# Router of a mixture-of-experts layer: the gate's high and low weights in one 128-column tile, the two sums joined by the turn of the scores

## Chip, cores and metric

One core of one Trainium2 chip. The metric is the time of one execution on the device, in microseconds, as the median of several executions. Matrix products run on TensorE (PE, with its weight loads as PEld), elementwise work on VectorE (DVE) and ScalarE (ACT), a little on GpSimd (POOL); SyncE (SP) issues the DMAs.

## What is computed

A decoder layer over 2048 tokens (8 sequences of 256) of width 512: causal self-attention, layer norm, an attention over the heads of each token with a second input, layer norm, and a mixture-of-experts feed-forward, layer norm. All in float32. The part that matters here is the head of the feed-forward:

```python
scores = softmax(x @ gate_weight.T, axis=-1)        # 2048 x 64
topk_w, topk_idx = top_k(scores, 6)
w_dense = zeros(T, 64).at[arange(T)[:, None], topk_idx].add(topk_w)
flat = w_dense[:, inv_mapping]                       # 2048 x 8 x 8
scalar = flat.sum(-1)
soft = softmax(where(flat == 0, -1e9, flat), axis=-1)
y = einsum('fth,tf->th', experts(x, soft), scalar) + shared_expert(x)
```

The shared expert (inner width 704) needs no routing; the eight routed experts need `soft` and `scalar`.

## The kernel before

The program has three parts in a row: the self-attention (`attention`), the attention over heads (`cross`) and the feed-forward (`experts`). Each part is a block in which every engine has an instruction stream of its own, in the order in which the code is written; the streams meet at semaphores alone. `after(eng, s, n)` waits for semaphore s to reach n, and does nothing where n is zero or less.

Products keep float32 accuracy by splitting each operand in a high part (rounded to the format `F32R`) and a low part (what the rounding left): `copy` on ScalarE makes the high part, `sub` on VectorE the low one. The usual product is three TensorE multiplications, high by high, high by low and low by high (`three`, L1756 to L1760). The router's gate takes all four combinations, low by low too.

`experts` treats the shared expert as two experts of inner width 352 (e = 0 and 1) and then the eight routed ones (e = 2 to 9). For each expert it passes over four blocks of 512 tokens (tb = 0 to 3). In a block TensorE runs the gate and up projections for three tiles j of 128, 128 and 96 inner columns (24 multiplications of 512 columns each, into the `pair` tiles); ScalarE takes the silu of each (L1444), VectorE multiplies (L1672), both split the result in `HH` and `HL`, and TensorE runs the down projection in four slices of 128 tokens (`y_ps`), which VectorE adds to `xtok` (L1701).

The routing is threaded by hand through the blocks of e = 0 and 1. Each engine has a function `route(e, tb, j)` that places one step of it behind a given tile of a given block. For the four blocks of e = 0 the steps are:

- TensorE, ahead of the block's projections: `logits(tb)` (L1762 to L1773). It multiplies the gate's weights (512 x 64, in 4 chunks of 128 rows, split in the tiles `GH` and `GL`) with the block's tokens (`XH`, `XL`): 4 chunks x 4 combinations, 16 multiplications, summed in partitions 0 to 63 of `qa_ps`.
- ScalarE: `logits_out(tb)` (L1369) copies the sum to the SBUF tile `lgT`, 64 x 512.
- TensorE, ahead of the projections of tile j = 1: `logits_turned(tb)` (L1775) transposes `lgT` in four pieces of 128 tokens into `qd_ps` (128 x 256).
- VectorE, behind tile j = 0: `logits_in(tb)` (L1523) copies the turned scores to `sc`. Maxima, exponentials, the ranking and so on follow in later blocks.

Later steps turn in a similar way. `mapped(h)` (L1798) multiplies eight pieces of the float32 tile `tT` with the float32 tile `sel`, without the rounded format, once for each half h of the tokens. `vals` (L534) in the self-attention is another plain float32 multiplication.

Ahead of block 0, ScalarE splits `GH` from the landed weights `g_raw` (L1419) and VectorE makes `GL` (L1609), which `logits(0)` waits for (`gate_lo`). Behind these both engines split the first expert's weights: `GUH` on ScalarE and `GUL` on VectorE, tile by tile as they land (`gu_split`), then `DWH` and `DWL`. The first projection waits for the first of the `GUL` (`w_gu`). VectorE goes on to `selection()` (L1513 to L1521).

Of the kernel before, what the change touches and what calls it, by code (L numbers as in the profile page):

```python
# [5 lines left out]
ALU = mybir.AluOpType  # L6
ACT = mybir.ActivationFunctionType
F32, F32R = mybir.dt.float32, mybir.dt.float32r
AX_X = mybir.AxisListType.X

P = 128
# [3 lines left out]
KC = D // P  # L15
TB = 512
# [4 lines left out]
E = F * K8  # L21
# [15 lines left out]
def after(eng, s, count):  # L37

    if not (isinstance(count, int) and count <= 0):
        eng.wait_ge(s, count)  # L40
# [1088 lines left out]
def experts(nc, A, landing, ident, x2T, xtok, scal, soft_f, soft_hl):  # L1129


    F32, F32R = mybir.dt.float32, mybir.dt.float32r
    with ExitStack() as ctx:
        def sb(name, shape, dt=F32):
            return ctx.enter_context(nc.sbuf_tensor(name, shape, dt))

        def sem(name):
            return ctx.enter_context(nc.semaphore(name))
# [14 lines left out]
        XH, XL = sb("XH", [P, KC, TB], F32R), sb("XL", [P, KC, TB], F32R)  # L1153
# [11 lines left out]
        with ExitStack() as router:  # L1165
            def rt(name, shape, dt=F32):
                return router.enter_context(nc.sbuf_tensor(name, shape, dt))

            GH, GL, g_raw = rt("GH", [P, KC, E], F32R), rt("GL", [P, KC, E], F32R), rt("g_raw", [P, KC, E])
            inv_i, inv_f, neg, sel = rt("inv_i", [E, E], mybir.dt.int32), rt("inv_f", [E, E]), rt("neg", [E, E]), rt("sel", [E, E])  # L1170
            row_i, row = rt("row_i", [E, 1], mybir.dt.int32), rt("row", [E, 1])
            sc = rt("sc", [P, 2, HN, E])
            ex = rt("ex", [P, 2, HN, E])
            ext, rest = rt("ext", [P, HN, E + 2]), rt("rest", [P, HN, E + 2])
            top, col, col2 = rt("top", [P, HN, 8]), rt("col", [P, HN, F]), rt("col2", [P, HN, F])
            lgT, tT = rt("lgT", [E, TB]), rt("tT", [E, 2, TB])
            soft_h, soft_l = rt("soft_h", [E, 2, TB], F32R), rt("soft_l", [E, 2, TB], F32R)
        QBH, QBL = sb("QBH", [P, 2, I], F32R), sb("QBL", [P, 2, I], F32R)
        QD = sb("QD", [P, NI, 2 * KR], F32R)
# [6 lines left out]
        qa_ps = ctx.enter_context(nc.psum_tensor("qa_ps", [P, TB], F32))  # L1186
        qd_ps = ctx.enter_context(nc.psum_tensor("qd_ps", [P, TB], F32))
# [18 lines left out]
        l_gate, l_inv, gate_hi, gate_lo = (sem(n) for n in ("l_gate", "l_inv", "gate_hi", "gate_lo"))  # L1206
        lg_done, lg_rdy, tok_done, tok_rdy = (sem("g_" + n) for n in ("lg_done", "lg_rdy", "tok_done", "tok_rdy"))
# [147 lines left out]
        def _(act):  # L1355
            copy = lambda out, src: nc.scalar.activation(out, src, ACT.Copy)  # L1356

            def gu_split(e, j):
                act.wait_ge(l_gu[j], 16 * (e + 1))
                after(act, gu_done, NI * NB * (e - 1) + NI * (NB - 1) + j + 1)  # L1360
                copy(GUH[j][:], gu_raw[j][:]).then_inc(gu_hi, 1)

            def dw_split(e):
                act.wait_ge(l_dw, 32 * (e + 1))
                after(act, y_done, NB * 4 * e)
                copy(DWH[:, 0:NI - 1, :], dw_raw[:, 0:NI - 1, :])
                copy(DWH[0:ITILES[-1], NI - 1, :], dw_raw[0:ITILES[-1], NI - 1, :]).then_inc(dw_hi, 1)

            def logits_out(tb):  # L1369
                act.wait_ge(lg_done, tb + 1)  # L1370
                after(act, tok_done, tb)
                copy(lgT[:], qa_ps[0:E, :]).then_inc(lg_rdy, 1)

            def score_exps(h):
                act.wait_ge(ex_rdy, h + 1)
# [40 lines left out]
            for k in range(KC):  # L1416
                copy(XH[:, k, :], x2T[:, k, 0:TB]).then_inc(xh_rdy, 1)
            act.wait_ge(l_gate, 16)
            copy(GH[:], g_raw[:]).then_inc(gate_hi, 1)  # L1419
            gu_split(0, 0), gu_split(0, 1), gu_split(0, 2), dw_split(0)  # L1420

            def body(e, routed, nxt):
                f = e - 2
                for tb in range(NB):
# [14 lines left out]
                    if not routed and e == 0:  # L1439
                        logits_out(tb)  # L1440
# [52 lines left out]
        def _(dve):  # L1493
            sub = lambda out, a, b: nc.vector.tensor_tensor(out, a, b, ALU.subtract)  # L1494

            def gu_split(e, j):
                dve.wait_ge(gu_hi, NI * e + j + 1)
                sub(GUL[j][:], gu_raw[j][:], GUH[j][:].bitcast(F32)).then_inc(w_gu, 1)

            def dw_split(e):  # L1500
                dve.wait_ge(dw_hi, e + 1)
                sub(DWL[:, 0:NI - 1, :], dw_raw[:, 0:NI - 1, :], DWH[:, 0:NI - 1, :].bitcast(F32))
                M = ITILES[-1]
                sub(DWL[0:M, NI - 1, :], dw_raw[0:M, NI - 1, :], DWH[0:M, NI - 1, :].bitcast(F32)).then_inc(w_dw, 1)
# [101 lines left out]
                dve.wait_ge(xh_rdy, k + 1)  # L1606
                sub(XL[:, k, :], x2T[:, k, 0:TB], XH[:, k, :].bitcast(F32)).then_inc(xl_rdy, 1)
            dve.wait_ge(gate_hi, 1)
            sub(GL[:], g_raw[:], GH[:].bitcast(F32)).then_inc(gate_lo, 1)  # L1609
            gu_split(0, 0), gu_split(0, 1), gu_split(0, 2), dw_split(0)  # L1610
            selection()

# [140 lines left out]
        def _(pe):  # L1753
            mm = nc.tensor.matmul
# [7 lines left out]
            def logits(tb):  # L1762

                if tb == 0:
                    pe.wait_ge(gate_lo, 1)
                elif tb < NB - 1:
                    pe.wait_ge(lg_rdy, tb)
                else:
                    pe.wait_ge(wdT_rdy, 2)
                for k in range(KC):  # L1770
                    for n, (w, x) in enumerate(((GH, XH), (GH, XL), (GL, XH), (GL, XL))):
                        last = mm(qa_ps[0:E, :], w[:, k, :], x[:, k, :], start=(k == 0 and n == 0), stop=(k == KC - 1 and n == 3))  # L1772
                last.then_inc(lg_done, 1)  # L1773

            def logits_turned(tb):  # L1775
                pe.wait_ge(lg_rdy, tb + 1)
                after(pe, tok_rdy, tb)
                for i in range(4):
                    last = nc.tensor.transpose(qd_ps[:, i * E:(i + 1) * E], lgT[:, i * P:(i + 1) * P], ident[0:E, 0:E])
                last.then_inc(tok_done, 1)  # L1780

            def turned(h, b, done):
# [36 lines left out]
            def route(e, tb, j):  # L1819

                it = e * NB + tb
                if it < NB and j == 1:
                    logits_turned(tb)
                if (it, j) in ((2, 3), (5, 3)):
                    picked_turned(it // 4, 0)
                if (it, j) in ((2, 4), (5, 4)):
                    picked_turned(it // 4, 1)
                if (it, j) == (3, 2):
                    mapped(0)
                if (it, j) in ((4, 2), (4, 3)):  # L1830
                    soft_turned(0, j - 2)
                if (it, j) == (6, 1):
                    mapped(1)
                if (it, j) in ((7, 1), (7, 2)):
                    soft_turned(1, j - 1)
# [9 lines left out]
            def body(e, routed, nxt):  # L1845
                f = e - 2
                for tb in range(NB):
# [14 lines left out]
                    if not routed and e == 0:  # L1862
                        logits(tb)
# [104 lines left out]
def program(nc, A):  # L1968

    with ExitStack() as ctx:  # L1970
        x2T = ctx.enter_context(nc.sbuf_tensor("x2T", [P, KC, T], F32))
        xtok = ctx.enter_context(nc.sbuf_tensor("xtok", [P, NT, D], F32))
        scal = ctx.enter_context(nc.sbuf_tensor("scal", [P, NT, F], F32))
        soft_f = nc.dram_tensor("soft_f", [F, K8, T], F32).ap()
        soft_hl = nc.dram_tensor("soft_hl", [2, F, K8, T], F32).ap()
        splitter = Splitter(nc, ctx)
        ident = ctx.enter_context(nc.sbuf_tensor("ident", [P, P], F32))
        with nc.semaphore("ident_rdy") as ident_rdy, nc.Block() as block:
            @block.gpsimd
            def _(pool):  # L1980
                nc.gpsimd.memset(ident[:], 0.0).then_inc(ident_rdy, 1)
                pool.wait_ge(ident_rdy, 1)
                nc.gpsimd.affine_select(out=ident[:], in_=ident[:], compare_op=ALU.not_equal, fill=1.0,
                                        base=0, pattern=[[-1, P]], channel_multiplier=1)
        with ExitStack() as passage:
            way = Passage(nc, passage)
            with nc.sbuf_tensor("bo_rows", [P, D], F32) as bo:
                attention(nc, splitter, A, ident, bo, way, x2T, xtok)
            cross(nc, A, ident, way, x2T, xtok)
        landing = Landing(nc, ctx, A)  # L1990
        experts(nc, A, landing, ident, x2T, xtok, scal, soft_f, soft_hl)
# [53 lines left out]
```

## Time and profile before

| | |
|---|---|
| median of 3 runs | 1973.97 us (1970.2 to 1975.01) |
| profiled execution, its own time | 1971.45 us |
| span of its trace | 1969.7 us |
| mean granted TensorE clock | 0.985 |
| TensorE busy | 94% of the span |
| VectorE, ScalarE, GpSimd busy | 58%, 35%, 13% |
| the feed-forward's stretch | from 636 us to the end |

The page lists the busy time of each engine, then the span in 40 slices, the DMA queues, the chain of work that ended last, and the costliest groups of instructions. The trace answers closer questions: one line's or one tile's instructions, a stretch in order of time, the granted clock of a stretch. A row of a timeline gives the start, the length, the engine, the line and the operation, and in brackets how long the engine had been idle and what released it. Multiplications are pipelined: the record of one lasts longer than the step from its start to the next one's start, so a run of them is counted by steps.

### The profile page before, as it was taken

Reading aid. Unit: us, or ns where it says so; the run is one execution under the profiler, and the core shown is the slowest. Engines: PE = TensorE matmul, PEld = TensorE weight load, DVE = VectorE, ACT = ScalarE, POOL = GpSimd, SP = SyncE. Lnnn points to the kernel's source line nnn. Section 1 sums busy time; section 2 is a strip of 40 time slices with the busy share of each in tenths; the row PEclk is TensorE's granted clock in tenths of the full one; section 3 lists DMA queues with packets and bytes.
Section 4 is the critical chain, followed back from the end, with each engine's and each line's share of the span. In section 5 each row is a group of like instructions: output and inputs, shape, how many; then the busy total and the mean of one; then the engine's idle time right before and its main releaser. Section 6 shows DMA issues by size and latency. Waiting matters only on the chain.

```text
span 1969.7 us, 33383 instructions
## 1 busy us (share of the span) xinstructions
PE 1861.0 (94%) x12784; PEld 1487.3 (76%) x12784; DVE 1143.9 (58%) x1852; ACT 688.4 (35%) x1501; POOL 265.1 (13%) x239
## 2 busy tenths in 40 slices
PE   5899998899995999999999999999999999999997
PEld 4777777688884777777877778777778777787776
DVE  4555554667775345564565564664645655646565
ACT  5555665212121234342233232433322323324331
POOL 2333443433342000000000000000000000000000
PEclk9999999899998999999999999999999999999999
DMA  3000101100000203030020030020210300300011
GB/s 139 22 22 32 32 21 43 44 24 11 21 0 19 74 0 83 19 84 23 13 85 13 7 90 6 14 82 6 71 26 13 84 13 6 90 6 13 7 48 43
DMA packets 38911, 71.51 MB, mean 36 GB/s; under 512 B 7232, under 2 KB 15552, under 8 KB 38080
## 3 DMA queue, kind: packets, MB, share of 16 engines
q1 hardware_dynamic: 38848, 70.63, 11.7%
q8 instruction: 44, 0.72, 0.2%
q14 instruction: 19, 0.16, 0.0%
HBM read 64.85 MB, written 5.77 MB: 36 GB/s over the span
## 4 chain that ended last, share of the span: by engine, by line
PE 58%; DVE 6%; issue 2%; ACT 1%; DVEq 0%; POOLq 0%; POOL 0%
PE pair L1758 10%; PE pair L1760 10%; PE pair L1759 10%; PE y_ps L1758 3%; PE y_ps L1760 3%; PE y_ps L1759 3%; PE pair L1880 2%; PE pair L1881 2%; PE qa_ps L1758 2%; PE qa_ps L1760 2%; PE qa_ps L1759 2%; PE qd_ps L1934 1%; PE qd_ps L1935 1%; PE qa_ps L1772 1%; PE qd_ps L1758 1%
## 5 line engine op out<-in xcount | busy, mean ns | idle before, releaser
L1758 PE MATMUL pair<-XH,GUH 128*128 128x512 f32 (+1 forms) x960 | 376.2, 392 | 0.0
L1760 PE MATMUL pair<-XH,GUL 128*128 128x512 f32 (+1 forms) x960 | 375.3, 391 | 0.0
L1759 PE MATMUL pair<-XL,GUH 128*128 128x512 f32 (+1 forms) x960 | 374.6, 390 | 0.0
L1672 DVE TENSOR_TENSOR h<-pair,sg 128x512 f32<-128x512 f32 (+1 forms) x120 | 82.8, 690 | 381.9 <-ACT sg L1444 381.8
L1444 ACT ACTIVATE sg<-pair 128x512 f32<-128x512 f32 (+1 forms) x120 | 71.6, 597 | 501.1 <-PE pair L1881 406.4
L1760 PEld LDWEIGHTS pair<-XH,GUL 128*128 128x128 f32 (+1 forms) x960 | 171.7, 179 | 47.9
L1759 PEld LDWEIGHTS pair<-XL,GUH 128*128 128x128 f32 (+1 forms) x960 | 171.9, 179 | 47.0
L1758 PEld LDWEIGHTS pair<-XH,GUH 128*128 128x128 f32 (+1 forms) x960 | 171.6, 179 | 46.9
L1346 POOL TENSOR_TENSOR qb_raw<-qb_raw,qb_scale 128x704 f32<-128x704 f32 x8 | 13.7, 1711 | 1039.5 <-DMA qb_scale<-in_gu_scale 1039.5
L1494 DVE TENSOR_TENSOR HL<-h,HH 128x512 fp32r<-128x512 f32 (+1 forms) x120 | 83.0, 691 | 83.7 <-ACT HH L1356 83.7
L305 ACT ACTIVATE p<-front_ps,nm 128x128 f32<-128x128 f32 (+1 forms) x256 | 103.8, 428 | 78.6 <-DVE nm L396 78.6
L1758 PE MATMUL y_ps<-DWH,HH 128*128 128x512 f32 (+1 forms) x288 | 114.9, 399 | 4.7 <-DVE xtok L1701 4.1
L1760 PE MATMUL y_ps<-DWH,HL 128*128 128x512 f32 (+1 forms) x288 | 113.0, 392 | 0.0
L1759 PE MATMUL y_ps<-DWL,HH 128*128 128x512 f32 (+1 forms) x288 | 112.8, 392 | 0.0
L1356 ACT ACTIVATE HH<-h 128x512 fp32r<-128x512 f32 (+1 forms) x120 | 75.8, 632 | 98.8 <-DVE h L1672 98.8
L1356 ACT ACTIVATE G<-low 64x512 fp32r<-64x512 f32 x32 | 20.2, 632 | 216.9 <-DVE low L1646 216.9
L1494 DVE TENSOR_TENSOR XL<-xe,XH 128x512 fp32r<-128x512 f32 x128 | 82.5, 686 | 1.2
L1356 ACT ACTIVATE XH<-xe 128x512 fp32r<-128x512 f32 x128 | 70.0, 617 | 4.5 <-DVE xe L1666 4.5
L1758 PEld LDWEIGHTS y_ps<-DWH,HH 128*128 128x128 f32 (+1 forms) x288 | 54.2, 188 | 22.6 <-DVE xtok L1701 7.9
L396 DVE TENSOR_REDUCE nm<-front_ps 128x2 f32<-128x512 f32 (+1 forms) x96 | 62.3, 682 | 8.7 <-PE front_ps L549 7.3
L1760 PEld LDWEIGHTS y_ps<-DWH,HL 128*128 128x128 f32 (+1 forms) x288 | 54.1, 188 | 12.3
L1759 PEld LDWEIGHTS y_ps<-DWL,HH 128*128 128x128 f32 (+1 forms) x288 | 54.3, 189 | 11.3
(314 smaller groups left out, 4074.9 us busy)
## 6 DMA issues: line engine op xcount, KB each, us to landing
gu_raw<-in_gu SPq DMA_DIRECT2D x20, 512.0 KB, 4.2
wrep<-soft_f SPq DMA_DIRECT2D x64, 128.0 KB
dw_raw<-in_dw SPq DMA_DIRECT2D x10, 512.0 KB, 3.9
xT_raw<-in_xT SPq DMA_DIRECT2D x8, 512.0 KB, 3.8
x_raw<-in_x SPq DMA_DIRECT2D x8, 512.0 KB, 3.5
out<-xtok SPq DMA_DIRECT2D x4, 1024.0 KB, 4.2
gu_raw<-in_gu SPq DMA_DIRECT2D x10, 384.0 KB, 3.1
c_raw<-in_cT SPq DMA_DIRECT2D x7, 512.0 KB, 3.9
```

Source lines behind the costliest of these rows:

```text
L305: done = nc.scalar.activation(probs[:, u, kv, :], s_ps[unit][:, at:at + keys], ACT.Exp, bias=nm[:, u, n:n + 1], accum_out=sums[:, u, n:n + 1])
L396: nc.vector.tensor_reduce(nm[:, u, at:at + heads], s_ps[unit][:].rearrange("p (v s) -> p v s", v=heads), AX_X, ALU.max, negate=True).then_ ...
L1356: copy = lambda out, src: nc.scalar.activation(out, src, ACT.Copy)
L1444: nc.scalar.activation(sg[0:M, b, :], pair[b][0][0:M, :], ACT.Silu).then_inc(silu_rdy, 1)
L1494: sub = lambda out, a, b: nc.vector.tensor_tensor(out, a, b, ALU.subtract)
L1672: nc.vector.tensor_tensor(h[0:M, b, :], pair[b][1][0:M, :], sg[0:M, b, :], ALU.mult).then_inc(h_rdy, 1)
L1758: mm(out, wh, xh, start=first, stop=False)
L1759: mm(out, wh, xl, start=False, stop=False)
L1760: return mm(out, wl, xh, start=False, stop=last)
L1772: last = mm(qa_ps[0:E, :], w[:, k, :], x[:, k, :], start=(k == 0 and n == 0), stop=(k == KC - 1 and n == 3))
L1880: mm(pair[b][c][0:M, :], QBH[:, c, cols], S2[:], start=False, stop=False)
L1881: last = mm(pair[b][c][0:M, :], QBL[:, c, cols], S2[:], start=False, stop=True)
```

## The change

The tiles `GH` and `GL` become the two halves of one tile `GHL` of 128 columns. `logits` then needs two multiplications for each chunk (`GHL` with `XH`, `GHL` with `XL`) in place of four. Their sums stand in all 128 partitions of `qa_ps`: the 64 of the high weights above the 64 of the low ones. `lgT` is copied with 128 partitions. `logits_turned` no longer transposes: it multiplies each piece of `lgT` (128 x 128, as weights) by the new tile `both`, two 64 x 64 identities one above the other, so that the turn and the sum of the two halves are one operation. `both` is made by VectorE from two slices of `ident`, right behind the low half of `GHL`; the first turn waits for it.

```diff
--- before.py
+++ after.py
@@ -1166,14 +1166,14 @@
             def rt(name, shape, dt=F32):
                 return router.enter_context(nc.sbuf_tensor(name, shape, dt))
 
-            GH, GL, g_raw = rt("GH", [P, KC, E], F32R), rt("GL", [P, KC, E], F32R), rt("g_raw", [P, KC, E])
+            GHL, g_raw = rt("GHL", [P, KC, 2 * E], F32R), rt("g_raw", [P, KC, E])
             inv_i, inv_f, neg, sel = rt("inv_i", [E, E], mybir.dt.int32), rt("inv_f", [E, E]), rt("neg", [E, E]), rt("sel", [E, E])
             row_i, row = rt("row_i", [E, 1], mybir.dt.int32), rt("row", [E, 1])
             sc = rt("sc", [P, 2, HN, E])
             ex = rt("ex", [P, 2, HN, E])
             ext, rest = rt("ext", [P, HN, E + 2]), rt("rest", [P, HN, E + 2])
             top, col, col2 = rt("top", [P, HN, 8]), rt("col", [P, HN, F]), rt("col2", [P, HN, F])
-            lgT, tT = rt("lgT", [E, TB]), rt("tT", [E, 2, TB])
+            lgT, tT, both = rt("lgT", [P, TB]), rt("tT", [E, 2, TB]), rt("both", [P, E])
             soft_h, soft_l = rt("soft_h", [E, 2, TB], F32R), rt("soft_l", [E, 2, TB], F32R)
         QBH, QBL = sb("QBH", [P, 2, I], F32R), sb("QBL", [P, 2, I], F32R)
         QD = sb("QD", [P, NI, 2 * KR], F32R)
@@ -1369,7 +1369,7 @@
             def logits_out(tb):
                 act.wait_ge(lg_done, tb + 1)
                 after(act, tok_done, tb)
-                copy(lgT[:], qa_ps[0:E, :]).then_inc(lg_rdy, 1)
+                copy(lgT[:], qa_ps[:]).then_inc(lg_rdy, 1)
 
             def score_exps(h):
                 act.wait_ge(ex_rdy, h + 1)
@@ -1416,7 +1416,7 @@
             for k in range(KC):
                 copy(XH[:, k, :], x2T[:, k, 0:TB]).then_inc(xh_rdy, 1)
             act.wait_ge(l_gate, 16)
-            copy(GH[:], g_raw[:]).then_inc(gate_hi, 1)
+            copy(GHL[:, :, 0:E], g_raw[:]).then_inc(gate_hi, 1)
             gu_split(0, 0), gu_split(0, 1), gu_split(0, 2), dw_split(0)
 
             def body(e, routed, nxt):
@@ -1606,7 +1606,8 @@
                 dve.wait_ge(xh_rdy, k + 1)
                 sub(XL[:, k, :], x2T[:, k, 0:TB], XH[:, k, :].bitcast(F32)).then_inc(xl_rdy, 1)
             dve.wait_ge(gate_hi, 1)
-            sub(GL[:], g_raw[:], GH[:].bitcast(F32)).then_inc(gate_lo, 1)
+            sub(GHL[:, :, E:2 * E], g_raw[:], GHL[:, :, 0:E].bitcast(F32)).then_inc(gate_lo, 1)
+            nc.vector.tensor_tensor(both[:], ident[:, 0:E], ident[:, E:2 * E], ALU.add).then_inc(gate_lo, 1)
             gu_split(0, 0), gu_split(0, 1), gu_split(0, 2), dw_split(0)
             selection()
 
@@ -1768,15 +1769,18 @@
                 else:
                     pe.wait_ge(wdT_rdy, 2)
                 for k in range(KC):
-                    for n, (w, x) in enumerate(((GH, XH), (GH, XL), (GL, XH), (GL, XL))):
-                        last = mm(qa_ps[0:E, :], w[:, k, :], x[:, k, :], start=(k == 0 and n == 0), stop=(k == KC - 1 and n == 3))
+                    for x in (XH, XL):
+                        last = mm(qa_ps[:], GHL[:, k, :], x[:, k, :], start=k == 0 and x is XH, stop=k == KC - 1 and x is XL)
                 last.then_inc(lg_done, 1)
 
             def logits_turned(tb):
                 pe.wait_ge(lg_rdy, tb + 1)
                 after(pe, tok_rdy, tb)
+                if tb == 0:
+                    pe.wait_ge(gate_lo, 2)
+
                 for i in range(4):
-                    last = nc.tensor.transpose(qd_ps[:, i * E:(i + 1) * E], lgT[:, i * P:(i + 1) * P], ident[0:E, 0:E])
+                    last = mm(qd_ps[:, i * E:(i + 1) * E], lgT[:, i * P:(i + 1) * P], both[:], start=True, stop=True)
                 last.then_inc(tok_done, 1)
 
             def turned(h, b, done):
```

TensorE's stream at the head of block 0, where `qa_ps` takes the scores of the gate, `XH` and `XL` are the tokens' split halves and `pair` begins the projections. The last chunk before:

```order
L1772 MATMUL qa_ps<-XH,GH 64x512
L1772 MATMUL qa_ps<-XL,GH 64x512
L1772 MATMUL qa_ps<-XH,GL 64x512
L1772 MATMUL qa_ps<-XL,GL 64x512
L1758 MATMUL pair<-XH,GUH 128x512
```

And with the change:

```order
L1773 MATMUL qa_ps<-XH,GHL 128x512
L1773 MATMUL qa_ps<-XL,GHL 128x512
L1759 MATMUL pair<-XH,GUH 128x512
L1760 MATMUL pair<-XL,GUH 128x512
L1761 MATMUL pair<-XH,GUL 128x512
```

The rows of a chunk come four times in each of the four blocks, so 16 rows of 64 partitions have become 8 of 128, and the projections follow 8 rows sooner.

TensorE's stream between the projections of tiles j = 0 and j = 1 of block 0, where `qd_ps` takes the turned scores. Before:

```order
L1760 MATMUL pair<-XH,GUL 128x512
L1779 MATMUL qd_ps<-ident,lgT 128x64 x4
L1758 MATMUL pair<-XH,GUH 128x512
L1759 MATMUL pair<-XL,GUH 128x512
L1760 MATMUL pair<-XH,GUL 128x512
```

And with the change:

```order
L1761 MATMUL pair<-XH,GUL 128x512
L1783 MATMUL qd_ps<-both,lgT 128x64 x4
L1759 MATMUL pair<-XH,GUH 128x512
L1760 MATMUL pair<-XL,GUH 128x512
L1761 MATMUL pair<-XH,GUL 128x512
```

The turn keeps its place and its four pieces; what changes is the tile that multiplies and the kind of operation (a transposition before, a float32 multiplication now).

VectorE's stream ahead of block 0, the difference of the two:

```order
 L1494 TENSOR_TENSOR XL<-x2T,XH 128x512 x4
-L1494 TENSOR_TENSOR GL<-g_raw,GH 128x256
+L1494 TENSOR_TENSOR GHL<-g_raw,GHL 128x4x64
+L1610 TENSOR_TENSOR both<-ident 128x64
 L1494 TENSOR_TENSOR GUL<-gu_raw,GUH 128x1024 x2
 L1494 TENSOR_TENSOR GUL<-gu_raw,GUH 128x768
```

One instruction is added between the gate's low half and the first split of the expert weights.

## Rows read from the trace of the kernel before

**Rows 1.** Page, parts 1 and 4: the whole span.

```profile
span 1969.7 us, 33383 instructions
PE 1861.0 (94%) x12784; PEld 1487.3 (76%) x12784; DVE 1143.9 (58%) x1852; ACT 688.4 (35%) x1501; POOL 265.1 (13%) x239
...
PE 58%; DVE 6%; issue 2%; ACT 1%; DVEq 0%; POOLq 0%; POOL 0%
```

**Rows 2.** Chain in order of time, 630 to 800 us: start us, us, what.

```profile
639.91 6.58 PE qa_ps L1772 x16
...
672.53 3.70 PE qa_ps L1772 x16
...
676.24 0.24 PE pair L1758
...
732.59 3.70 PE qa_ps L1772 x16
...
741.75 0.39 PE qd_ps L1779 x4
...
747.78 1.93 PE qd_ps L1806 x16
```

**Rows 3.** Line L1772's instructions: duration ns min/median/max, first and last start us, forms.

```profile
L1772 PE MATMUL qa_ps<-XH,GH x16: 390/398/657, 639.9 to 735.2; 128*64 128x512 f32 x16
```

**Rows 4.** Lines L1779 and L1806's instructions; timeline, L534.

```profile
L1779 PE MATMUL qd_ps<-ident,lgT x16: 221/223/273, 651.9 to 741.9; 64*128 64x64 f32 x16
...
L1806 PEld LDWEIGHTS qd_ps<-sel,tT x32: 183/188/188, 747.7 to 824.9; 64*128 64x128 f32 x32
L1806 PE MATMUL qd_ps<-sel,tT x32: 272/272/320, 747.7 to 824.9; 64*128 64x64 f32 x32
...
316.42 1.95 PE L534 MATMUL j_ps<-wv_sb,xT_raw 128*128 128x128 f32 x16
```

**Rows 5.** TensorE by windows: stretch, length, PE busy (x), granted clock, DMA.

```profile
644.00:645.00 1.00, 1.00 (x3) 0.50 0.85 219
645.00:646.00 1.00, 1.00 (x4) 0.60 1.06 337
646.00:647.00 1.00, 1.00 (x6) 1.00 0.93 327
```

**Rows 6.** Timeline, entry of block 0: start us, us, engine line op.

```profile
639.91 0.66 PE L1772 MATMUL qa_ps<-XH,GH 128*64 128x512 f32 x1 [4.64 <-DVE GL L1494]
...
640.36 1.06 ACT L1356 ACTIVATE GUH<-gu_raw 128x1024 fp32r<-128x1024 f32 x1 [1.59 <-DMA gu_raw<-in_gu]
...
641.45 3.48 DVE L1494 TENSOR_TENSOR GUL<-gu_raw,GUH 128x1024 fp32r<-128x1024 f32 x3 [1.69 <-ACT GUH L1356]
...
643.35 0.63 PE L1772 MATMUL qa_ps<-XH,GH 128*64 128x512 f32 x1
...
645.87 0.39 PE L1772 MATMUL qa_ps<-XH,GL 128*64 128x512 f32 x1
...
647.97 1.28 ACT L1444 ACT_TABLE_LOAD   x1
...
650.32 0.07 DVE L1521 MEMSET ext<- 128x16 f32 x1
...
651.99 0.60 ACT L1444 ACTIVATE sg<-pair 128x512 f32<-128x512 f32 x1 [2.73 <-PE pair L1760]
```

**Rows 7.** Line L1519, a small VectorE sum; tile gu_raw, time to landing.

```profile
L1519 DVE TENSOR_TENSOR inv_f<-inv_f,neg x1: 216/216/216, 649.7 to 649.7; 64x64 f32<-64x64 f32 x1
...
DMA to landing us min/median/max: 3.0/3.7/5.5
```

**Rows 8.** Timelines of ScalarE and VectorE, block 3.

```profile
736.33 0.59 ACT L1356 ACTIVATE lgT<-qa_ps 64x512 f32<-64x512 f32 x1 [5.20 <-PE qa_ps L1772]
...
742.42 0.69 DVE L1672 TENSOR_TENSOR h<-pair,sg 128x512 f32<-128x512 f32 x1 [9.10 <-ACT sg L1444]
```

## The prediction

> **What bounds the kernel now.** I read the page first: TensorE is busy for 94% of the span, and the chain that ended last runs mostly through it [rows 1]. What leaves TensorE's stream shortens the run, if it lies on that chain and if no other engine then sets the pace. So I took the chain in order of time around the router. The gate's 16 multiplications stand in it as single pieces, 6.58 us in block 0 and 3.70 us in each of the next three (two of these are shown; the one at 702 us has the same length). The four turns stand in it too, with 0.39 or 0.40 us each, of which one is shown [rows 2]. All that the change touches on TensorE is therefore on the path.
>
> Two views then say what else could take over. ScalarE copies the gate's sum 5 us after its last work, with nothing queued ahead, and VectorE stands idle for 9.10 us before its first product of block 3, waiting for ScalarE's silu, which waits for TensorE [rows 8]; blocks 1 and 2 show the same idle time there. In blocks 1 to 3 the other engines thus follow TensorE, and an earlier gate moves the whole block forward. Block 0 is different: it begins with loads, splits and a slow clock, and I treat it by itself.
>
> **Part 1: eight multiplications fewer in each block.** In blocks 1 to 3 a step of the gate is 3.70 / 16 = 0.231 us. The record of one such multiplication is longer (median 398 ns [rows 3]), but they overlap, so the step counts. The new multiplications fill 128 partitions where the old ones filled 64. The projections already fill 128, and a step of theirs is 0.23 to 0.24 us in the same chain [rows 2]; the wider weights cost nothing. Eight steps less are 8 x 0.231 = 1.85 us in a block.
>
> In block 0 a step takes about 0.43 us at first, because the granted clock is at the lower of its two levels, 1.2 GHz, and changes to 2.4 GHz near 645.8 us: the second from 645 to 646 shows 0.60, the one before 0.50, the one behind 1.00 [rows 5]. Fourteen of the 16 multiplications start before that (the fifteenth at 645.87 [rows 6]). With the change TensorE has the same work to begin at the same moment, and the slow stretch is filled by 8 gate multiplications and 6 projections. What drops out is eight steps at the later, full-speed price: again 1.85 us, not the 3.4 us that the slow steps would suggest.
>
> The condition is that the projections can really begin that early. The ninth gate multiplication now starts at 643.35; this becomes the first projection. It needs the first of the three `GUL` splits, which begin at 641.45 and take 3.48 us together [rows 6]; they have 1024, 1024 and 768 elements a partition, so the first takes about 3.48 x 1024 / 2816 = 1.27 us and ends at 642.72. A margin of 0.63 us remains. Further on, the silu's table load ends at 649.25 and `selection()` at 650.39; the first silu would move from 651.99 to about 650.1, so both are out of the way, the latter before VectorE's product needs the engine at 650.7 [rows 6]. The sum over four blocks is 4 x 1.85 = **7.40 us less**.
>
> **Part 2: the turn becomes a float32 multiplication.** The transposition of four pieces takes 0.395 us of the chain. Nothing in this trace is a float32 multiplication of 128 x 128 by 128 x 64, but two are close. `mapped` multiplies 64 x 128 by 64 x 64, 16 times in the program, and the trace has 32 records: two for each. Eight of these multiplications take 1.93 us of the chain [rows 2, 4], 0.241 us each. `vals` uses all 128 rows and 128 columns, and its eight multiplications (16 records) take 1.95 us [rows 4]. So rows and columns in this range change nothing. Four pieces then cost 1.93 / 2 = 0.965 us, which is 0.57 us more than before; for the ends of the range I take 0 (the turn costs no more than a transposition) and the price of the rival below. Four turns: **2.28 us more**.
>
> **Part 3: what is hidden.** `both` is one small VectorE sum, 216 ns by its nearest row, a sum of 64 x 64 [rows 7]. It stands between the low half of the gate and the first `GUL`, where VectorE waits 1.69 us for ScalarE [rows 6], so it costs nothing; without that cover it would cost 0.2 us once. The low half is written in four stretches of 64 instead of 256 in a row: same number of elements, no term. ScalarE's copy of `lgT` has 128 partitions: a silu of 128 x 512 from PSUM takes 0.60 us, the copy of 64 x 512 took 0.59 [rows 6, 8], and TensorE's next need of it is a whole projection tile later. The second wait on `gate_lo` is fulfilled 10 us before TensorE reaches it. No DMA is added, removed or moved.
>
> **The sum.** 7.40 - 2.28 = 5.12 us less. Against the profiled execution's own 1971.45 us that is 1966.3 us. The four executions shown (that one and the three timed) have a mean of 1972.7 and the three timed a median of 1973.97, so I put the change against the mean: **1967.5 us**, 0.26% less. I take 0.3%, 5.9 us, as what a measurement of this kernel can tell from no change. My own forecast lies just inside.
>
> **Rivals.** *A dearer turn.* The price of 0.241 us could be special to `mapped` and `vals`. If a float32 piece costs four times a transposition, a turn takes 4 x 0.395 = 1.58 us, the four cost 4.74 us more, and the net gain is 2.66 us: 1968.8 on the profiled execution's scale, 1970.0 on mine. For it: the shape is new. Against it: two other shapes agree at 0.24 us. The Trainium skill, "FP8 and Floating Point Precision", section "TensorE Precision Notes", says that a true float32 product makes four passes through the array, which speaks for this case. The trace shows two records where that rule counts four passes, and a price of 2.5 transpositions, so I go by the rows.
>
> *Block 0 gives its part back.* The gate's multiplications were also the cover for landing and splitting the first expert weights. The median landing in that tile is 3.7 us and the longest 5.5 [rows 7]; ScalarE began its first split only when the load had landed [rows 6]. A landing 1.8 us later would let TensorE wait 1.8 - 0.63 = 1.2 us, and at worst all 1.85 us are lost: 1969.4 on my scale. Against it: the margin is there in this execution.
>
> *More than the sum.* If the second record of a float32 multiplication hides behind its neighbours, the turn costs no more than before and the gain is 7.40 us: 1965.3. If also the clock rises sooner, each microsecond of that is worth half a microsecond.
>
> *Slower than before.* The mechanism would be pieces that do not overlap: a turn loads new weights for each of its eight records, and if each load and each product runs alone, a record costs 188 + 272 ns [rows 4], the turn 3.68 us, the four 13.1 us more. Less 7.40 that is 5.7 us slower: 1978.4. It decides from 0.28 us a record on ((1.85 + 0.395) / 8); `mapped` and `vals` step at 0.12, so this is unlikely.
>
> **How the numbers follow.** The sum as worked out, give or take a microsecond: 0.62. More than the sum: 0.13. A dearer turn: 0.11. Block 0 gives back: 0.10. Slower: 0.04. The range from 1963 to 1972 takes in all but the last, with 2 us at either end for executions that differ by 4.8 us among themselves. Of the forecast case some four in ten would be measured beyond 5.9 us, of the larger gain four in five, of the others few; together faster 0.38, same 0.58, slower 0.04.
>
> **What would show it.** The gate's line should have 32 multiplications, with chain pieces of about 1.85 us in blocks 1 to 3 and 3.4 us in block 0, and no wait of the first projection for `GUL`. The turn's line should have 32 records of some 0.12 us a step. The distance between the starts of block 1's and block 2's gates should shrink by 1.28 us, and nothing behind block 3 should change its length. I am wrong if the turn's pieces stand apart by more than 0.2 us, if TensorE shows a new wait in block 0, or if the later blocks stretch.

## The result, and the profile after

The changed kernel takes 1966.62 us as the median of 11 runs (1962.84 to 1971.64), the kernel before 1972.93 us, also of 11. The ratio of the means (1967.32 and 1972.67 us) is 0.9973, with a 95% interval of 0.9960 to 0.9986: 0.27% faster, between 2.8 and 7.9 us. The forecast was 0.26%.

The profiled execution has a span of 1961.1 us, 8.6 us less than the one of before, which is more than the 6.31 us between the medians. So two single executions must not be subtracted as they are; the parts below show which of the 8.6 us belong to the change.

The page, span and busy times, to be read beside [rows 1]: 16 matmul records fewer (32 fewer in the gate, 16 more in the turns), one VectorE instruction more, and the same 94% for TensorE.

```profile
span 1961.1 us, 33353 instructions
...
PE 1853.1 (94%) x12768; PEld 1487.1 (76%) x12768; DVE 1142.6 (58%) x1853; ACT 688.3 (35%) x1501; POOL 264.8 (14%) x239
```

The chain in order of time, as in [rows 2] (start, length, what):

```profile
638.36 3.71 PE qa_ps L1773 x8
...
647.54 0.84 PE qd_ps L1783 x8
...
668.42 1.86 PE qa_ps L1773 x8
...
675.75 0.84 PE qd_ps L1783 x8
...
696.62 1.86 PE qa_ps L1773 x8
...
725.43 1.86 PE qa_ps L1773 x8
...
739.12 1.93 PE qd_ps L1810 x16
```

The gate of blocks 1 to 3 is 1.86 us where it was 3.70, the turn 0.84 where it was 0.39 or 0.40. The starts of the gates give the length of whole blocks, waits and all. From block 1's gate to block 2's it is 28.20 us, where it was 29.72 (702.25 - 672.53; the row at 702 us is named in the prediction): 1.52 us less. From block 2's to block 3's it is 28.81 against 30.34, 1.53 less, and from block 3's gate to the mapping 13.69 against 15.19, 1.50 less. The forecast was 1.28 us a block. From the mapping to the end of the span it is 1222.0 us where it was 1221.9: behind block 3 nothing became longer or shorter.

Block 0 is 2.56 us shorter, but part of that is the clock. The second view to read is therefore the granted clock at the entry (stretch, length, PE busy, granted clock, DMA):

```profile
641.00:641.50 0.50, 0.50 (x3) 0.50 1.04 406
641.50:642.00 0.50, 0.50 (x3) 0.61 1.07 414
642.00:642.50 0.50, 0.50 (x4) 1.00 0.67 194
```

It went to full speed near 641.9 us, 3.5 us behind the first gate multiplication; before, 5.9 us lay between the two [rows 5, 6]. The part ahead of the router, which the change does not touch, was 1.55 us shorter as well (first gate multiplication at 638.36, not 639.91). So of the 8.6 us, 1.55 belong to the head, about 1.1 to the clock of block 0 (2.56 less the 1.44 found below at equal clocks), and the remaining 6 to the change.

How TensorE goes through the turn shows where the extra gain lies. Before, in block 3 (timeline of TensorE):

```profile
741.36 0.39 PE L1760 MATMUL pair<-XH,GUL 128*128 128x512 f32 x1
741.68 0.46 PE L1779 MATMUL qd_ps<-ident,lgT 64*128 64x64 f32 x4
742.07 0.50 PE L1758 MATMUL pair<-XH,GUH 128*128 128x512 f32 x1
742.40 0.39 PE L1759 MATMUL pair<-XL,GUH 128*128 128x512 f32 x1
```

After, in block 0:

```profile
647.14 0.40 PE L1761 MATMUL pair<-XH,GUL 128*128 128x512 f32 x1
647.38 1.00 PE L1783 MATMUL qd_ps<-both,lgT 128*128 128x64 f32 x8
648.18 0.48 PE L1759 MATMUL pair<-XH,GUH 128*128 128x512 f32 x1
648.50 0.39 PE L1760 MATMUL pair<-XL,GUH 128*128 128x512 f32 x1
```

From the last projection ahead of the turn to the second one behind it there would be two ordinary steps of 0.23 us without a turn. Before it is 1.04 us, so the turn lengthens the stream by 0.58; after it is 1.36, so by 0.90. The difference is 0.32 us, where the prediction had 0.57. Two things make it smaller: the eight records step at 0.84 / 8 = 0.105 us, not at the 0.12 of the mapping, and the first piece starts 0.24 us behind the last projection, where it was 0.32. The weight loads (PEld) show what differs ahead of the first piece; first those of before, block 1, then those of after:

```profile
681.09 0.19 PEld L1760 LDWEIGHTS pair<-XH,GUL 128*128 128x128 f32 x1
681.63 0.33 PEld L1779 LDWEIGHTS qd_ps<-ident,lgT 64*128 64x128 f32 x4 [0.35 <-issue]
```

```profile
675.12 0.19 PEld L1761 LDWEIGHTS pair<-XH,GUL 128*128 128x128 f32 x1
675.35 1.09 PEld L1783 LDWEIGHTS qd_ps<-both,lgT 128*128 128x128 f32 x8
```

The old turn's load of 64 rows begins 0.35 us after the projection's load has ended, and the profile finds no releaser for it ("issue"). The new turn's load of 128 rows follows without a pause.

Last, the entry of block 0, to be read beside [rows 6]:

```profile
637.79 0.42 DVE L1494 TENSOR_TENSOR GHL<-g_raw,GHL 128x256 fp32r<-128x256 f32 x1
638.13 0.22 DVE L1610 TENSOR_TENSOR both<-ident 128x64 f32<-128x64 f32 x1
...
638.36 0.77 PE L1773 MATMUL qa_ps<-XH,GHL 128*128 128x512 f32 x1 [4.65 <-DVE both L1610]
...
639.21 1.06 ACT L1356 ACTIVATE GUH<-gu_raw 128x1024 fp32r<-128x1024 f32 x1 [2.00 <-DMA gu_raw<-in_gu]
...
640.30 3.34 DVE L1494 TENSOR_TENSOR GUL<-gu_raw,GUH 128x1024 fp32r<-128x1024 f32 x3 [1.95 <-ACT GUH L1356]
...
641.48 0.58 PE L1773 MATMUL qa_ps<-XL,GHL 128*128 128x512 f32 x1
...
641.58 0.29 PEld L1759 LDWEIGHTS pair<-XH,GUH 128*128 128x128 f32 x1 [0.19 <-DVE GUL L1494]
...
641.90 0.40 PE L1759 MATMUL pair<-XH,GUH 128*128 128x512 f32 x1
```

The first gate multiplication is put down to `both`, but the code has it wait for the low half alone. It starts 0.15 us after that half is done (637.79 + 0.42 = 638.21), as it did before (0.14 us, 639.77 to 639.91); `both` costs nothing and is merely the last thing on VectorE that ended ahead of it. The margin of the first projection is gone in this execution: its weight load waited 0.19 us for the first `GUL`. The projection itself started 0.42 us after the last gate multiplication, one slow step, so nothing was lost. What came late was the load from memory: ScalarE's first split waited for it and began 0.85 us behind the first gate multiplication, where it was 0.45 [rows 6]. The clock has no part in it, as it rose (641.89) only when all eight gate multiplications had begun.

### The profile page after: what moved, and what is told of

It is laid out like the page before. It is cut to its first block, busy times and chain, and to the rows that moved or that the text cites. A ratio compares the mean times of both kernels' runs of the same rounds, so it can differ in the third digit from the quotient of the medians.

```text
span 1961.1 us, 33353 instructions
## 1 busy us (share of the span) xinstructions
PE 1853.1 (94%) x12768; PEld 1487.1 (76%) x12768; DVE 1142.6 (58%) x1853; ACT 688.3 (35%) x1501; POOL 264.8 (14%) x239
## 4 chain that ended last, share of the span: by engine, by line
PE 58%; DVE 6%; issue 2%; ACT 1%; DVEq 0%; POOLq 0%; POOL 0%
PE pair L1759 10%; PE pair L1761 10%; PE pair L1760 10%; PE y_ps L1759 3%; PE y_ps L1761 3%; PE y_ps L1760 3%; PE pair L1884 2%; PE pair L1885 2%; PE qa_ps L1759 2%; PE qa_ps L1761 2%; PE qa_ps L1760 2%; PE qd_ps L1938 1%; PE qd_ps L1939 1%; PE qd_ps L1759 1%; PE qd_ps L1761 1%
```

## Experiments

The measure in all of them is the distance from block 1's gate to block 2's gate, since it contains one gate, one turn and every wait of a block, at full clock in all executions.

**The wide gate with a transposed turn.** The turn becomes four transpositions of 128 x 128 into the whole of `qd_ps`; VectorE copies one half and then adds the other, in two instructions.

```diff
-                    last = mm(qd_ps[:, i * E:(i + 1) * E], lgT[:, i * P:(i + 1) * P], both[:], start=True, stop=True)
+                    last = nc.tensor.transpose(qd_ps[:, i * P:(i + 1) * P], lgT[:, i * P:(i + 1) * P], ident[:])
...
-                nc.vector.tensor_copy(sc[:, tb // 2, tb % 2 * 4:tb % 2 * 4 + 4, :],
-                                      qd_ps[:, 0:4 * E].rearrange("p (i e) -> p i e", e=E)).then_inc(tok_rdy, 1)
+                halves = qd_ps[:].rearrange("p (i s e) -> p i s e", s=2, e=E)
+                part = sc[:, tb // 2, tb % 2 * 4:tb % 2 * 4 + 4, :]
+                do(nc.vector.tensor_copy(part, halves[:, :, 0, :]))
+                nc.vector.tensor_tensor(part, halves[:, :, 1, :], part, ALU.add).then_inc(tok_rdy, 1)
```

> Keeps the gate's eight wide multiplications; the turn is four transpositions of 128 x 128 into all 512 columns of qd_ps, and VectorE adds the two halves in two instructions. Measure: the distance from block 1's gate to block 2's gate, 29.72 us before, 28.20 with the change. Theory A (pieces of 64 weight rows pay a gap ahead of their first weight load, pieces of 128 rows do not): the turn lengthens TensorE's stream by 0.45 us, as the four transpositions of ex do, so 27.74 us, and the whole kernel is about 1.8 us faster than with the change, 8 us faster than before. Theory B (no such gap, the step of a piece depends on its kind alone): the turn lengthens the stream by 0.59 us as before the change, so 27.88 us. Theory C (VectorE's second instruction is waited for): 28.2 us or more.

Measured: a median of 1966.14 us (6 runs), a ratio of 0.9961 (0.9947 to 0.9975) to the kernel before. The chain, then the weight loads at block 1's turn and VectorE's two instructions there:

```profile
668.12 1.86 PE qa_ps L1774 x8
...
675.45 0.44 PE qd_ps L1781 x4
...
695.85 1.86 PE qa_ps L1774 x8
```

```profile
674.83 0.19 PEld L1762 LDWEIGHTS pair<-XH,GUL 128*128 128x128 f32 x1
675.06 0.58 PEld L1781 LDWEIGHTS qd_ps<-ident,lgT 128*128 128x128 f32 x4
```

```profile
678.12 0.42 DVE L1527 COPY sc<-qd_ps 128x256 f32<-128x256 f32 x1
678.57 0.42 DVE L1528 TENSOR_TENSOR sc<-qd_ps,sc 128x256 f32<-128x256 f32 x1
```

The distance is 27.73 us, as theory A has it (27.74); B (27.88) is off by 0.15 and C by half a microsecond. The transpositions of 128 rows have no pause ahead of their load. VectorE's second instruction comes out of its idle time (1.59 us are left ahead of its next product) and costs nothing.

**The old gate with a float32 turn of 64 rows.**

```diff
-                    last = nc.tensor.transpose(qd_ps[:, i * E:(i + 1) * E], lgT[:, i * P:(i + 1) * P], ident[0:E, 0:E])
+                    last = mm(qd_ps[:, i * E:(i + 1) * E], lgT[:, i * P:(i + 1) * P], ident[0:E, 0:E], start=True, stop=True)
```

> The kernel before, its transposition of 64 rows replaced by a float32 multiplication with the 64 x 64 identity: the turn alone, with 64 rows. Measure: the distance from block 1's gate to block 2's gate, 29.72 us before. Theory A (64 weight rows pay a gap ahead of the first load): the turn lengthens TensorE's stream by 1.14 us as the mapping does for its share, against 0.59 for the transposition, so 30.27 us. Theory B (no gap, the same step as the turn with 128 rows, 0.91 us): 30.04 us. The clock of block 0: if the width of the gate decides when it rises, it rises some 5.9 us behind the first multiplication, as before; if chance does, at any time from 3 to 6 us.

Measured: one execution of 1976.35 us, slower than all but one of the runs of before on that chip. The chain, and the weight loads at block 1's turn:

```profile
675.60 3.70 PE qa_ps L1772 x16
...
684.76 1.03 PE qd_ps L1779 x8
...
705.98 3.70 PE qa_ps L1772 x16
```

```profile
684.15 0.19 PEld L1760 LDWEIGHTS pair<-XH,GUL 128*128 128x128 f32 x1
684.69 0.96 PEld L1779 LDWEIGHTS qd_ps<-ident,lgT 64*128 64x128 f32 x8 [0.35 <-issue]
```

The distance is 30.38 us: nearer to A (30.27) than to B (30.04). The pause of 0.35 us ahead of the load is back, and the eight records take 1.03 us of the chain where the same kind with 128 rows takes 0.84. So a float32 turn of 64 rows costs 0.66 us more than the transposition (30.38 - 29.72), near the 0.57 that the prediction had taken from the mapping, which has 64 rows too.

**The wide gate with the old turn.** The turn reads the upper 64 rows of `lgT` alone, so the scores leave out the low part of the gate's weights.

```diff
-                    last = mm(qd_ps[:, i * E:(i + 1) * E], lgT[:, i * P:(i + 1) * P], both[:], start=True, stop=True)
+                    last = nc.tensor.transpose(qd_ps[:, i * E:(i + 1) * E], lgT[0:E, i * P:(i + 1) * P], ident[0:E, 0:E])
```

> The changed kernel, with the turn transposing only the upper 64 rows of the copied sums: the scores leave out the low part of the gate's weights. This is the gate's part alone. Measure: the distance from block 1's gate to block 2's gate. Theories A and B: eight steps less than before and the old turn, 29.72 - 1.84 = 27.88 us, with the idle time ahead of the turn's first weight load back (0.35 us). Rival: part of the gate's gain was lost elsewhere and only the new turn hid it, then 28.2 us or more. The clock of block 0: about 3.3 us behind the first multiplication if the gate's width decides, any time from 3 to 6 us if chance does.

Measured: 1971.14 us in one execution. Its chain:

```profile
675.85 1.86 PE qa_ps L1773 x8
...
683.17 0.40 PE qd_ps L1783 x4
...
703.73 1.86 PE qa_ps L1773 x8
```

The distance is 27.88 us, to the hundredth what the gate's part alone should give. Nothing of it is lost in a block.

**The old gate with the new turn.**

```diff
-                copy(lgT[:], qa_ps[0:E, :]).then_inc(lg_rdy, 1)
+                copy(lgT[0:E, :], qa_ps[0:E, :]).then_inc(lg_rdy, 1)
...
+            nc.vector.memset(lgT[E:P, :], 0.0).then_inc(gate_lo, 1)
...
-                    last = nc.tensor.transpose(qd_ps[:, i * E:(i + 1) * E], lgT[:, i * P:(i + 1) * P], ident[0:E, 0:E])
+                    last = mm(qd_ps[:, i * E:(i + 1) * E], lgT[:, i * P:(i + 1) * P], both[:], start=True, stop=True)
```

> The kernel before with the gate's four multiplications a chunk, but the sums copied into the upper half of a 128-row tile whose lower half is zero, and turned by the float32 multiplication with both. This is the new turn alone, with 128 rows. Measure: the distance from block 1's gate to block 2's gate. Theories A and B: 29.72 + 0.91 - 0.59 = 30.04 us, with the turn's eight records in 0.84 us of the chain and no idle time ahead. Rival (the turn is cheap only behind the short gate): 30.29 us, the predicted 0.57 us more. The clock of block 0: about 5.9 us behind the first multiplication if the gate's width decides, any time from 3 to 6 us if chance does.

Measured: 1978.73 us in one execution. Its chain:

```profile
677.06 3.70 PE qa_ps L1774 x16
...
686.24 0.84 PE qd_ps L1784 x8
...
707.11 3.70 PE qa_ps L1774 x16
```

The distance is 30.05 us: 0.33 us for the new turn, whatever gate stands ahead of it. Together the two single parts are -1.84 and +0.33; the change has -1.52.

**What moves the clock in block 0.** So far the clock had risen 3.5 us behind the first gate multiplication in the three executions with a wide gate, and 5.9, 4.3 and 5.4 us behind it in the three with a narrow one. That looks like an effect of the change, worth about a microsecond. Four runs were made to tell it from chance. First, 16 wide multiplications, with the sum halved in the copy:

```diff
-                copy(lgT[:], qa_ps[:]).then_inc(lg_rdy, 1)
+                nc.scalar.activation(lgT[:], qa_ps[:], ACT.Copy, scale=0.5).then_inc(lg_rdy, 1)
...
-                    for x in (XH, XL):
-                        last = mm(qa_ps[:], GHL[:, k, :], x[:, k, :], start=k == 0 and x is XH, stop=k == KC - 1 and x is XL)
+                    for n, x in enumerate((XH, XL, XH, XL)):
+                        last = mm(qa_ps[:], GHL[:, k, :], x[:, k, :], start=k == 0 and n == 0, stop=k == KC - 1 and n == 3)
```

> The changed kernel with the eight wide multiplications of each gate run twice over and the sum halved in the copy: 16 multiplications of 128 columns, where the kernel before has 16 of 64. It parts the gate's width from its count. In the runs so far the clock rose 3.5, 3.6 and 3.5 us behind the first gate multiplication where the gate was wide, and 5.9, 4.3 and 5.4 us where it was narrow. Theory W (the width decides): 3.4 to 3.7 us, in the middle of the gate's work. Theory N (chance): anything from 3.4 to 6 us. The distance from block 1's gate to block 2's gate: 28.20 + 1.85 = 30.05 us by either.

The first gate multiplication and the granted clock behind it:

```profile
642.09 6.49 PE qa_ps L1773 x16
```

```profile
646.50:647.50 1.00, 1.00 (x4) 0.50 1.04 281
647.50:648.50 1.00, 1.00 (x6) 0.91 0.65 230
```

The clock rose near 647.7, 5.6 us behind, with a wide gate. The distance is 30.08 us (30.05 expected): a step of the gate costs nearly the same at either width (0.233 us against 0.231). Then eight narrow ones, with the old turn; the scores again leave out the low part of the gate's weights:

```diff
-                        last = mm(qa_ps[:], GHL[:, k, :], x[:, k, :], start=k == 0 and x is XH, stop=k == KC - 1 and x is XL)
+                        last = mm(qa_ps[0:E, :], GHL[:, k, 0:E], x[:, k, :], start=k == 0 and x is XH, stop=k == KC - 1 and x is XL)
```

> The changed kernel with eight multiplications by the high weights alone, 64 columns wide, turned by the old transposition: the scores leave out the low part of the gate's weights. It differs from the run of the wide gate with the old turn in the width alone. Theory W: the clock rises later than the 3.5 us of that run, 4 us or more behind the first gate multiplication, although the gate is as short. Theory N: anything from 3.4 to 6 us. The distance from block 1's gate to block 2's gate: 27.88 us by either, since a narrow step costs what a wide one does.

Measured: 5.6 us, and a distance of 27.88 us. Then the two kernels themselves once more, with no edit:

> The kernel before, as another draw of the clock in block 0. Theory W: the clock rises 4 us or more behind the first gate multiplication. Theory N: anything from 3.4 to 6 us. The distance from block 1's gate to block 2's gate: 29.72 us.

> The changed kernel, as another draw of the clock in block 0. Theory W: the clock rises 3.4 to 3.7 us behind the first gate multiplication. Theory N: anything from 3.4 to 6 us. The distance from block 1's gate to block 2's gate: 28.20 us.

The kernel before: 5.5 us. The changed kernel, whose first gate multiplication was at 635.92:

```profile
641.00:641.50 0.50, 0.50 (x2) 0.50 0.98 311
641.50:642.00 0.50, 0.50 (x3) 0.70 0.87 295
```

The clock rose at 641.8, 5.9 us behind. Theory W falls: with the two executions timed below, wide gates had 3.5 to 6.0 us, narrow ones 4.3 to 5.9. The three against three was chance; what decides when the clock rises stays open. All executions with a trace:

| kernel | first gate at, us | clock rises after, us | block 0 to 1, us | block 1 to 2, us |
|---|---|---|---|---|
| before | 639.9 | 5.9 | 32.62 | 29.72 |
| before, again | 641.1 | 5.5 | 32.46 | 29.72 |
| changed | 638.4 | 3.5 | 30.06 | 28.20 |
| changed, again | 635.9 | 5.9 | 31.18 | 28.20 |
| changed, timed again | 641.0 | 5.6 | 31.00 | 28.20 |
| wide gate, transposed turn | 638.5 | 3.5 | 29.61 | 27.73 |
| the same, timed again | 643.6 | 6.0 | 30.76 | 27.73 |
| old gate, float32 turn of 64 rows | 643.1 | 4.3 | 32.49 | 30.38 |
| wide gate, old turn | 646.2 | 3.5 | 29.69 | 27.88 |
| old gate, new turn | 644.4 | 5.4 | 32.70 | 30.05 |
| sixteen wide | 642.1 | 5.6 | 32.82 | 30.08 |
| eight narrow | 639.6 | 5.6 | 30.65 | 27.88 |

The rise is worked out from windows of a quarter of a microsecond: the one whose mean lies between 0.50 and 1.00 holds it. At equal clocks (5.9 us) block 0 is 32.62 us before and 31.18 with the change: 1.44 us less. The other pair that is nearly equal (5.5 and 5.6) gives 32.46 and 31.00, 1.46 less.

**The changed kernel and the transposed turn, side by side.** No edits beyond those above.

> The changed kernel, timed on the same chip and in the same call as the next run. By the lengths of the blocks in the traces it should take 4 x 1.52 = 6.1 us less than the kernel before, a ratio of 0.9969; if the gate's gain were partly given back behind block 3, less than 4 us, 0.998 or more. Expected interval some 0.0014 to either side. The clock of block 0 is one more draw: 3.4 to 6 us behind the first gate multiplication.

> The wide gate with the turn by four 128 x 128 transpositions, timed beside the changed kernel. By its blocks, which are 0.47 us shorter than those of the changed kernel, it should take 4 x 0.47 = 1.9 us less than that one and 8.0 us less than the kernel before, a ratio of 0.9960. If VectorE's second instruction or a later wait takes this back, the ratio is that of the changed kernel, 0.9969. A difference of 0.0009 is below what five rounds can tell apart with certainty.

Measured: the changed kernel 1968.03 us (11 runs), a ratio of 0.9974 (0.9963 to 0.9985); the transposed turn 1964.23 us (5 runs), 0.9951 (0.9933 to 0.9969). Both beat the kernel before. The blocks of the second are shorter by 0.47 us in every trace, four times over 1.9 us; the times lie on the same side, but their intervals overlap, and that it is faster than the changed kernel is shown by the traces alone.

## Why the prediction was right, and where it missed

- **The gate: right.** A gate of 3.70 us became one of 1.86; 64 or 128 columns of weights cost the same step. The gate's part alone shortens a block by 1.84 us, against 1.85.
- **Block 0 by the full-speed price: right.** At equal clocks it is 1.44 us shorter, near the 1.52 of the other blocks, and not by the slow price of the eight steps. Its chain piece was named as 3.4 us and is 3.71. A clock that rises 2.4 us sooner (3.5 against 5.9) shortens the changed kernel's block 0 by 1.12 us, about half, as the prediction said.
- **The turn: the term that was mis-sized.** The prediction priced four float32 pieces at 0.965 us, 0.57 us more than before. They take 0.84 us of the chain, and the stream grows by 0.32 us. The step that failed is "rows and columns in this range change nothing", drawn from two rows that agree. The mapping has 64 weight rows, and rows do count: eight float32 records of 64 rows take 1.03 us in the turn, of 128 rows 0.84, and the block is 0.33 us longer with 64 (30.38 against 30.05). `vals` has 128 rows, but multiplies 128 columns where the turn has 64; that this hid the difference fits, but was not tried apart. The sum also left the start of the turn as it was, 0.32 us behind the last projection; the pause there belongs to pieces of 64 rows, and with 128 it is 0.24. The four turns cost 1.3 us, not 2.28.
- **The sum.** From the block lengths it is 1.44 + 1.52 + 1.53 + 1.50 = 6.0 us, where the prediction had 5.12. The measured 0.27% is 5.3 us with 2.5 to either side, and holds both. That forecast and ratio lie within 0.01% of each other is luck, since the turns were priced 1.0 us too high.
- **The shorter cover: the margin was smaller than said.** The prediction kept 0.63 us for the first `GUL`, expected no wait, and named a new wait in block 0 as a sign of being wrong. The weight load of the first projection did wait 0.19 us. The margin was counted to the start of the projection, but its weight load comes first (0.29 us here), and the expert weights landed later than in the trace of before. In seven executions with eight gate multiplications ScalarE's first split began 0.45 to 0.66 us behind the first of them in five, all without such a wait, and 0.85 and 0.88 us behind it in two, this one and the eight narrow, both with one. The projection followed the gate by one slow step in both. So the mechanism of the rival *Block 0 gives its part back* showed itself, but its price was not paid.
- **The dearer turn, and the turn without overlap: wrong.** The records step at 0.105 us. The Trainium skill, "FP8 and Floating Point Precision", section "TensorE Precision Notes", counts four passes for a true float32 product; the trace has two records a piece, and a turn at 2.1 times the transposition's 0.395 us, so the rule did not give the price here.
- **Hidden parts: right.** `both` took 0.22 us in VectorE's idle time, the copy of 128 rows 0.60 us against 0.59.
- **The base of the forecast.** A mean of the executions shown, instead of the profiled one, was the better base: the kernel before has a median of 1972.93, and 1972.7 was used.

## What to carry to other kernels

A multiplication with 64 columns of weights costs the step of one with 128, so two halves that multiply the same moving operand belong side by side in one set of weights, if the sum of the halves can be had cheaply later; here a turn that was due anyway made it. Price the replacement by a row of the same height, not of the same kind alone: here a turn of 64 weight rows was dearer than one of 128, by 0.15 us as transposition (27.88 against 27.73) and by 0.33 as float32 product. When two rows agree on a price but differ from the new operation in different ways, their agreement does not show that neither way counts. And compare two executions by the length of a repeated block, not by their spans: the part of the program that nobody touched differed by ten microseconds here, the change was worth six.

## What the runs showed of the hardware

- **A small product of 64 weight rows between products of 128 pays a pause.** Its weight load began 0.35 us after the load ahead of it had ended, for the transposition and for the float32 product alike; with 128 rows there was no pause, in either kind. The first piece then started 0.32 us behind the last projection, not 0.23 or 0.24. What in the chip makes it wait was not tried. The Trainium skill, "TensorE: Matmul & The Clock Gate", section "Part 3: Packing small matmuls — row/col tiling", says that weight loads overlap with running multiplications only when the row group differs. Here loads of the same 128 rows overlapped (0.19 us each, at a step of 0.23), and the load of 64 rows began only 0.32 us after the last projection had started, with the first piece itself; so the measurement decides against that sentence for this kernel.
- **The clock's rise scatters.** After the same entry, with TensorE busy from its first gate multiplication on, it came 3.5 to 6.0 us later in twelve executions, whatever the gate's width. The Trainium skill, "TensorE: Matmul & The Clock Gate", section "Part 1: The HAM clock gate (the "warmup" mystery)", says that one kernel shows a different number of slow multiplications from run to run; the traces agree, with 8 begun ahead of the rise in one execution of the changed kernel and 14 in another. The first gate itself came between 635.9 and 646.2 us, in code that is the same in all of these kernels; the clock may have its part in that, as TensorE's step at the start of the program fell from 0.21 to 0.12 us near 21 us in the kernel before and near 24 us with the eight narrow ones, but how much of the ten microseconds it makes was not measured.
- **A float32 product of 128 x 128 by 128 x 64 is two records of 0.105 us each**, so 0.21 us a piece of the chain, and a transposition of 128 x 128 is 0.11 (0.44 us for four).
